# An attention and top-2 expert kernel: another form of the output norm, another order of weight loads, a 128-row last quarter

## The diff under test

The norm of `Z` is divided otherwise. Over eight steps VectorE takes statistics of `Z`, four token tiles a step, with `bn_stats`. In two further steps it turns them into the mean and the inverse deviation of all 32 tiles at once, with one Newton iteration of three rounds. In sixteen steps it then applies them, two tiles a step, with two fused passes and an addition of `beta`. The first weights (`w13`) are loaded three tiles ahead in place of two. The last quarter of the down product takes all 128 rows, and GpSimd clears rows 0 to 63 of that quarter of `gated_t` once.

```diff
-            with eng.Fori(0, B // 2) as i:
+            with eng.Fori(0, 2) as i:
                 for s in range(2, 6):
-                       (When(i, (s - 2) // 2, 2), s % 2))
+                       ("measure", When(i, s - 2, 4)))
+            for j in range(10, 12):                          # ("invert", j - 10)
+            with eng.Fori(0, 2) as i:                        # steps 12 to 19: ("settle first half", ...)
+            with eng.Fori(0, 2) as i:                        # steps 20 to 27: ("settle second half", ...)
+            with eng.Fori(0, 2) as i:                        # steps 28 to 35: None
...
@@ sync, tile
-                if has(2):
-                    w = at(2)
+                if has(3):
+                    w = at(3)
                     expert = sp.value_load(tex[0:1, bass.ds(w.number(), 1)], min_val=0, max_val=E_ - 1)
                     if not w.first:
                         sp.wait_ge(up_half_ready, w.two_before(2, 2))
                     sp.dma_start(w13_s[w.par]..., w13[bass.ds(expert, 1)]...)
+                if has(2):
+                    w = at(2)
+                    expert = sp.value_load(tex[0:1, bass.ds(w.number(), 1)], min_val=0, max_val=E_ - 1)
                     if not w.first:
                         sp.wait_ge(expert_out_ready, w.two_before(1, 1))
                     sp.dma_start(w2_s[w.par]..., w2t[bass.ds(expert, 1)]...)
...
@@ gpsimd
-                if settled and settled[1] == 0:
-                    tiles = bass.ds(settled[0].number() * 2, 2)
+                if also and also[0] in ("measure", "settle first half"):
+                    n = also[1] if also[0] == "measure" else When(also[1].turn + 2, also[1].r, 4)
+                    tiles = bass.ds(n.number() * 2, 2)
                     nc.gpsimd.tensor_tensor(X[:, tiles, :], X[:, tiles, :], XN[:, tiles, :], ALU.add)
+            pool.wait_ge(weighed, 4 * B)
+            for i in range(2):
+                nc.gpsimd.memset(gated_t[i][0:IR, 3, :], 0.0).then_inc(gated_cleared, 1)
...
@@ vector
-            def settle(w, part):                             # 21 linked instructions over two steps
-                if part == 0:
-                    link(nc.vector.reduce_sum(mu, z, AXX))
-                    link(TS(mu, mu, 1.0 / C, None, ALU.mult))
-                    link(TT(z, z, wide(mu), ALU.subtract))
-                if part == 1:
-                    link(TT(norm_sq, z, z, ALU.mult))
-                    link(nc.vector.reduce_sum(a, norm_sq, AXX))
...
-                if part == 3:
-                    link(TT(z, z, wide(u), ALU.mult))
-                    link(TT(z, z, gam_b[:].unsqueeze(1).broadcast_to([P, 2, C]), ALU.mult))
-                    link(TT(z, z, bet_b[:].unsqueeze(1).broadcast_to([P, 2, C]), ALU.add))
-                    dve.wait_ge(x_plus_xn_ready, w.all(1, 1))
-                    link(TT(X[:, tiles, :], X[:, tiles, :], z, ALU.add))
+            def measure(n):
+                for k in range(4):
+                    at_tile = n.number() * 4 + k
+                    nc.vector.bn_stats(moments[:, bass.ds(at_tile, 1), :]..., Z[:, bass.ds(at_tile, 1), :]...)
+            def invert(part):
+                if part == 0:                                # moments of the two halves to mean and variance
+                    dve.wait_ge(measured, NT)
+                    link(...)                                # 7 instructions on 128x32
+                else:
+                    root(sv["a"], sv["y"], sv["u"], sv["v"], link)
+                    link(nc.vector.reciprocal(sv["rs"], sv["y"]))
+            def settle(n):
+                for k in range(2):
+                    STT(z[k], z[k], st["mean"][:, tile_of[k]], gam_b[:], ALU.subtract, ALU.mult)
+                dve.wait_ge(x_plus_xn_ready, n.all(1, 1))
+                TT(X[:, both, :], X[:, both, :], bet_b[:].unsqueeze(1).broadcast_to([P, 2, C]), ALU.add)
+                dve.wait_ge(settled, n.all(5, 3))
+                for k in range(2):
+                    STT(x_of, z[k], st["rs"][:, tile_of[k]], x_of, ALU.mult, ALU.add)
...
@@ tensor
+                    if w.zero:
+                        pe.wait_ge(gated_cleared, 2)
                     for q in range(4):
-                        k = slice(0, P) if q < IW else slice(IR, P)
-                        last = mm(OUT[:, 0, :], w2_s[w.par][k, q, :], gated_t[w.par][k, q, :],
+                        last = mm(OUT[:, 0, :], w2_s[w.par][:, q, :], gated_t[w.par][:, q, :],
```

More of the change, by code:

```diff
@@ L176, in build @@
         result = [v[:, 0].rearrange("p (s h) d -> p s (h d)", s=2)[:, :, 0:C] for v in values]
-        norm_sq, norm_small = values[0][:, 1].rearrange("p (s h) d -> p s (h d)", s=2)[:, :, 0:C], [sb(f"norm_small{i}", [P, 2]) for i in range(5)]
+        moments = rest[:].rearrange("p a t -> p (a t)")[:, 0:NT * 6].rearrange("p (t f) -> p t f", f=6)
         EARLY = ctx.enter_context(nc.psum_tensor("EARLY", [P, 4, T], F32))
@@ L213, in build @@
         rrms_ready, slot_rows_step = sem("rrms_ready"), sem("slot_rows_step")
-        ranks_copied, norm_step, results_in = sem("ranks_copied"), sem("norm_step"), [sem(f"results_in{c}") for c in range(ENDS)]
+        ranks_copied, measured, settled, results_in = sem("ranks_copied"), sem("measured"), sem("settled"), [sem(f"results_in{c}") for c in range(ENDS)]
         selection_ready, ranks_counted, gap_ready, gap_exp_ready = sem("selection_ready"), sem("ranks_counted"), sem("gap_ready"), sem("gap_exp_ready")
@@ L226, in build @@
         N_SHAPED = N_CONST + 13
+        gated_cleared = sem("gated_cleared")
         GATE_BANKS, UP_BANKS = [EARLY[:, 0:2, :], EARLY[:, 2:4, :]], [MAX_BANKS[:, i, :].rearrange("p (c t) -> p c t", c=2) for i in range(2)]
@@ L260, in tile_steps @@
                 do(lambda off: When((j + off) // 4, (j + off) % 4, 4), lambda off: 0 <= j + off < NM, None)
-            with eng.Fori(0, B // 2) as i:
+            with eng.Fori(0, 2) as i:
                 for s in range(2, 6):
                     do(lambda off: When(i + (s + off) // 4, (s + off) % 4, 4), lambda off: True,
-                       (When(i, (s - 2) // 2, 2), s % 2))
-            for j in range(2 * B + 2, NM + 1):
+                       ("measure", When(i, s - 2, 4)))
+            for j in range(10, 12):
+                do(lambda off: When((j + off) // 4, (j + off) % 4, 4), lambda off: True, ("invert", j - 10))
+            with eng.Fori(0, 2) as i:
+                for s in range(12, 16):
+                    do(lambda off: When(i + (s + off) // 4, (s + off) % 4, 4), lambda off: True,
+                       ("settle first half", When(i, s - 12, 4)))
+            with eng.Fori(0, 2) as i:
+                for s in range(20, 24):
+                    do(lambda off: When(i + (s + off) // 4, (s + off) % 4, 4), lambda off: True,
+                       ("settle second half", When(i + 2, s - 20, 4)))
+            with eng.Fori(0, 2) as i:
+                for s in range(28, 32):
+                    do(lambda off: When(i + (s + off) // 4, (s + off) % 4, 4), lambda off: True, None)
+            for j in range(36, NM + 1):
                 do(lambda off: When((j + off) // 4, (j + off) % 4, 4), lambda off: 0 <= j + off < NM, None)
@@ L346, in _, with tile @@
             sp.wait_ge(scattered, 16 * 2 * NT)
-            def tile(at, has, settled):
+            def tile(at, has, also):
                 if has(3):
@@ L923, in do @@
                     rank(1)
-            N_LN = 21
-            def settle(w, part):
[L931 to L949, removed]
-                if part == 0:
-                    link(nc.vector.reduce_sum(mu, z, AXX))
-                    link(TS(mu, mu, 1.0 / C, None, ALU.mult))
-                    link(TT(z, z, wide(mu), ALU.subtract))
-                if part == 1:
-                    link(TT(norm_sq, z, z, ALU.mult))
-                    link(nc.vector.reduce_sum(a, norm_sq, AXX))
[L958 to L964, removed]
-                if part == 3:
-                    link(TT(z, z, wide(u), ALU.mult))
-                    link(TT(z, z, gam_b[:].unsqueeze(1).broadcast_to([P, 2, C]), ALU.mult))
-                    link(TT(z, z, bet_b[:].unsqueeze(1).broadcast_to([P, 2, C]), ALU.add))
-                    dve.wait_ge(x_plus_xn_ready, w.all(1, 1))
-                    link(TT(X[:, tiles, :], X[:, tiles, :], z, ALU.add))
@@ new lines, in measure @@
+            def measure(n):
+                for k in range(4):
+                    at_tile = n.number() * 4 + k
+                    nc.vector.bn_stats(moments[:, bass.ds(at_tile, 1), :].rearrange("p o f -> p (o f)"),
+                                       Z[:, bass.ds(at_tile, 1), :].rearrange("p o c -> p (o c)")).then_inc(measured, 1)
+            def invert(part):
+                if part == 0:
+                    dve.wait_ge(measured, NT)
+                    link(TT(sv["mean"], moments[:, :, 1], moments[:, :, 4], ALU.add))
+                    link(TS(sv["mean"], sv["mean"], 0.5, None, ALU.mult))
```

(31 more changed lines are left out.)

## The computation

```python
x  = L0_attn_x                                # (16, 256, 128) f32: B, T, C
xn = layernorm(x)                             # eps 1e-5, no scale
# attention, 16 heads of 8, causal, key and query masks
Q, K, V = relu(xn @ W + b) for each of q, k, v
out  = softmax(mask(Q K^T / sqrt(8))) * query_mask @ V  +  xn
attn = gamma * (out - mean) / sqrt(mean((out - mean)**2) + 1e-8) + beta
# experts: 8 of them, width 448, the best 2 for each of the 4096 tokens
h    = rms_weight * xn * rsqrt(mean(xn * xn) + 1e-6)
top_w, top_i = top_k(softmax(h @ gate_w^T), 2);  top_w /= sum(top_w)
moe  = sum over the two of  top_w * (silu(h @ w1^T) * (h @ w3^T)) @ w2^T
return x + attn + (xn + moe)
```

## The kernel as it stood

| | before |
|---|---|
| median of 3 runs | 702.22 us (695.72 to 703.25) |
| profiled execution | 699.19 us, span 697.0 us |
| mean granted TensorE clock | 0.907 |
| PE, DVE, ACT, POOL busy, share of the span | 68%, 69%, 35%, 40% |
| expert steps, 440 to 640 us: PE busy in each 40 us | 37.97, 36.70, 35.45, 35.38, 37.02 us |
| the same, DVE busy | 32.81, 33.76, 34.60, 34.51, 34.26 us |
| landing of one tile's first weights (448 KB), median | 3.6 us |

### Profiler output for the unedited kernel

One profiled execution on the slowest core, in us unless ns is written; L12 is line 12 of the kernel. 1 busy time (PEld: TensorE's weight loads), 2 busy tenths in 40 slices (PEclk: granted clock), 3 DMA queues, 4 the chain that ended last, 5 costly groups with the idle time before them and its releaser, 6 DMA issues.

```text
span 697.0 us, 13395 instructions
## 1 busy us (share of the span) xinstructions
PE 476.0 (68%) x4297; PEld 338.7 (49%) x4297; DVE 478.5 (69%) x967; ACT 244.4 (35%) x514; POOL 276.4 (40%) x319
## 2 busy tenths in 40 slices
PE   0001076366887788688887777989899899899930
PEld 0000075144554455455554545767667667767720
DVE  5999998357576655365556623688888888888515
ACT  0046433023454544454444571222222222222200
POOL 7126771033322644254555350433433443344330
PEclk9999999998778988798888998999999999999985
DMA  5008999845333554355455013555464554554539
GB/s 144 9 0 98 138 66 51 196 100 113 80 63 93 143 123 124 92 120 120 119 126 142 22 53 127 168 170 164 137 167 148 145 166 145 157 154 150 160 104 292
DMA packets 105087, 85.22 MB, mean 122 GB/s; under 512 B 18733, under 2 KB 91762, under 8 KB 105042
## 3 DMA queue, kind: packets, MB, share of 16 engines
q1 hardware_dynamic: 100498, 75.22, 48.5%
q0 software_dynamic: 4544, 9.38, 4.1%
HBM read 52.65 MB, written 29.33 MB: 118 GB/s over the span
## 4 chain that ended last, share of the span: by engine, by line
PE 36%; DVE 33%; issue 11%; DMA 6%; POOL 5%; SPq 4%; ACT 3%; DVEq 2%; POOLq 0%; ACTq 0%
DVE row_max L789 7%; PE EARLY L1236 5%; PE MAX_BANKS L1069 4%; PE OUT L1105 4%; PE MAX_BANKS L1242 3%; PE OUT L1278 3%; PE MAX_BANKS L1057 3%; DVE XN L752 3%; PE EARLY L1081 2%; PE MISC L1145 2%; POOL y_tok L513 2%; DMA tmp<-in_w 2%; SPq L342 2%; DVE tmp L667 2%; PE OUT L1109 1%
## 5 line engine op out<-in xcount | busy, mean ns | idle before, releaser
L789 DVE TENSOR_REDUCE row_max<-MAX_BANKS 128x4 f32<-128x1024 f32 (+1 forms) x96 | 117.5, 1224 | 103.2 <-PE MAX_BANKS L1057 102.1
L1236 PE MATMUL EARLY<-tmp 128*128 128x256 f32 x312 | 87.4, 404 | 23.2 <-DVE tmp L1004 15.1
L1069 PE MATMUL MAX_BANKS<-k_ops,q_ops 51*128 51x256 bf16 (+1 forms) x512 | 47.0, 297 | 64.1 <-DVE row_max L789 55.3
L581 ACT ACTIVATE p<-EARLY 128x1024 f32<-128x1024 f32 x64 | 66.3, 1036 | 54.7 <-PE EARLY L1057 47.3
L513 POOL DMA_INDIRECT y_tok<-values,aux x78 | 76.4, 979 | 17.7 <-issue 15.4
L1278 PE MATMUL OUT<-p,tmp 128*128 128x256 f32 (+1 forms) x312 | 81.4, 392 | 0.0
L1236 PEld LDWEIGHTS EARLY<-tmp 128*128 128x128 f32 x312 | 55.0, 196 | 42.2 <-issue 30.5
L487 POOL DMA_INDIRECT slots<-tmp,slot x64 | 62.4, 975 | 17.9 <-issue 17.3
L1040 PE MATMUL EARLY<-ident,XN 128*128 128x128 f32 x32 | 7.8, 424 | 89.0 <-DVE XN L754 70.4
L1242 PE MATMUL MAX_BANKS<-tmp 128*128 128x256 f32 x234 | 66.5, 395 | 0.0
L511 POOL TENSOR_TENSOR tick<-zero 128x1 f32<-128x1 f32 x39 | 7.4, 190 | 146.6 <-DVE values L997 146.6
(11 more groups left out here) (208 smaller groups left out, 1010.1 us busy)
## 6 DMA issues: line engine op xcount, KB each, us to landing
tmp<-in_w SPq DMA_DIRECT2D x39, 448.0 KB, 3.6
tmp<-in_w2t SPq DMA_DIRECT2D x39, 256.0 KB, 2.7
scr_parts<-part SPq DMA_DIRECT2D x32, 192.0 KB
q_ops<-scr_parts SPq DMA_DIRECT2D x32, 192.0 KB
k_ops<-scr_parts SPq DMA_DIRECT2D x32, 192.0 KB
slots<-out_t SPq DMA_DIRECT2D x1, 5070.0 KB, 41.0
tmp<-slots SPq DMA_DIRECT2D x39, 130.0 KB, 2.7
scr_parts<-part SPq DMA_DIRECT2D x32, 128.0 KB
```

Source lines behind the costliest of these rows:

```text
L581: nc.scalar.activation(exp_early[g % 2][:], EARLY[:], ACT.Exp, scale=SCALE).then_inc(early_exp_ready, 1)
L789: nc.vector.reduce_max(top_of, MAX_BANKS[:].rearrange("p j (h k) -> p j h k", h=n), AXX).then_inc(maxima_ready, 1)
L1069: mm(banks[j][:, i, :], q[j][0:MROW, first + i, q0:q0 + P], k[j][0:MROW, first + i, 0:width], start=(i == 0), stop=False, skip_group_check ...
L1236: last = mm(GATE_BANKS[h][:, q, :], wt[:, 2 * h + q, :], tile_t[w.par], start=(q == 0), stop=True, skip_group_check=True)
```

## Forecast, written ahead of the run

The prediction took VectorE's norm chain, with late first weights, as the bound, and TensorE afterwards. Norm 27 us plus last quarter 8 us is 35 us, some 2 us come back: 702 - 33 = 669 us, 657 to 684 eight times in ten.

## Measured

Faster: a run takes 5.9% less time than it did.

The changed kernel takes 656.94 us (median of 4 runs, 655.24 to 658.95), the kernel before 701.67 us with the runs made beside it (695.72 to 703.25). The ratio is 0.9411, 95% interval 0.9364 to 0.9458: 41 us or 5.9% less, with 38 to 45 us inside the interval.

What follows compares the result with a forecast made beforehand.

Steps and rivals of the forecast that it cites:

- The bound before: Expert steps: with a share of the norm 6.43 us, bound by VectorE's linked norm instructions; without it 5.58 us, TensorE's need.
- The new norm's size: VectorE's norm in the expert steps: sixteen applying steps at 1.6 us in place of three to five, measuring about 1 us.
- The norm's 27 us: 32 expert steps: VectorE falls under TensorE's 5.58 us, so 32 x (6.43 - 5.58) = 27 us go; earlier weights keep loads off.
- The last quarter's 8 us: Down products and gate products behind them: dropping the 64-row form saves 39 x 0.4 = 16 us, half counted, 8 us.
- The 2 us that were to come back: Some 2 us of the saving lost again in the two inverting steps and in stray waits.
- The way to the other side: Applying steps: fused passes held behind GpSimd, loads late, steps above 6.4 us, kernel 710 us; slower by over 1% 0.02.

## Looking back

### Why the prediction was right, and which term was off

The prediction was 669 us, 657 to 684 us eight times in ten; the median of 656.94 us lies at the lower edge of that range.

The main cause of the 41 us is that VectorE's in-order queue was the bound in the 32 steps that carried the old output norm, and no longer is. With only the old norm put back and the two other parts of the change left in, the kernel took 689.76 us beside 695.12 us for the kernel before on the same chip: a ratio of 0.9937, 0.6 of the 5.9 points. With no norm on VectorE at all the ratio to the kernel before was 0.9416, the changed kernel's is 0.9411. The other two parts turn that opening into its full size; as long as VectorE binds, both together bring only these 4 us.

- **The bound before.** The prediction said that a step with a share of the norm takes 6.43 us because of VectorE, and one without it 5.58 us because of TensorE. This was right. With the old norm put back and TensorE needing only 5.19 us, a step still took 6.42 us on average. A pair of 6.99 and 5.59 us was filled by 2.3 us of expert work, 4.41 or 2.99 us of norm, and 0.3 us of gap.
- **The new norm's size.** The prediction put an applying step at 1.6 us and it has 2.19 us by durations: the fused passes take 393 and 441 ns and not 300. A measuring step is 1.11 us, where about 1 was said. Both leave VectorE under TensorE's step, and with no norm on VectorE at all the ratio was the same, so the miss cost nothing that could be measured.
- **The norm's 27 us.** The prediction booked 32 x (6.43 - 5.58) = 27 us for the norm, with the earlier weights as its condition. With the new norm alone the kernel took 677.94 us in place of 695.12, 17 us less, because the loop of the first weights then binds. With the new norm and the earlier weights, and only the 64-row quarter put back, the ratio was 0.9643, or 25 us less than before, near those 27. The condition was right but had no price: with the first weights alone put back to two tiles ahead the kernel took 673.12 us, 20 us more by the ratios. The loop from one step's gate products over the next load to the next gate products then took 5.69 us on average, against 5.19 us of TensorE.
- **The last quarter's 8 us: the term that was mis-sized.** The prediction found 16 us (39 x 0.4) and booked half, as part of the excess might be latency. With the 64 rows put back alone the kernel took 670.71 us, 16 us more than the changed kernel by the ratios, and both excesses returned in each step: 1.92 in place of 1.73 us for the down products and 1.06 in place of 0.86 us for the gate products behind them. The whole of it was real. The Trainium skill states in TensorEngine Tiling, Key Properties, that changing the tiling mode drains TensorE. The trace is in keeping with it, with 0.19 us more in the group that holds the 64-row product and 0.20 us more in the group behind it, but it does not show a drain as such. With that term in full the sum is 27 + 16 - 2 = 41 us, inside the measured 38 to 45 us and 661 us in place of 669; the median is another 4 us lower, and no run says why.
- **The 2 us that were to come back.** They were booked for the two inverting steps and stray waits. The chain after shows 0.4 us at the inverting steps and no other wait of TensorE from 440 to 620 us.
- **The way to the other side.** It was that the fused passes would be held behind GpSimd's instructions and keep VectorE over 6.4 us. Some were held, as VectorE's queue in one step of the changed kernel shows; unheld, the last line is 0.61 us:

```profile
508.48 0.61 DVE L972 SCALAR_TENSOR_TENSOR Z<-Z,st_mean,gam_b 128x128 f32 x2
509.00 0.42 DVE L975 TENSOR_TENSOR X<-X,bet_b 128x256 f32 x1
509.54 1.37 DVE L979 SCALAR_TENSOR_TENSOR X<-Z,st_rs,X  x2
```

  From 493 to 535 us the norm of a step occupied the queue for 1.7 to 2.8 us beside some 2.3 us of expert work, at most 5.1 us where TensorE takes 5.19. The room was just enough, and TensorE waited nowhere in the applying steps.
- **The clock.** The sum had no term for it. Before, a gap of 1.76 us of TensorE was followed by a granted clock of 0.55 for 3.4 us, and the mean over 440 to 620 us was 0.97; after, it is 1.00. What this gave back was not measured by itself.

How the old norm's 3.7 us a step divide into work and waits between its links is settled only roughly. With 128 independent passes added to the changed kernel, which bring the norm's busy time on VectorE to some 95 us where the old norm has 103, it took 673.91 us, 14 us more than the changed kernel; putting the old norm back cost 5.3 points, 37 us. Candidates for the 23 us between them are the 8 us less of work, the spacing of linked instructions, the uneven steps of a pair, and TensorE's lower clock (0.97 against 1.00 over 440 to 620 us). No run took these apart.

### What to carry to other kernels

In a software pipeline of equal steps, price each engine's queue and each load loop for one step, and take the longest; gains of parts under the longest do not add, and here putting three parts back one at a time cost 37, 20 and 16 us, 73 in all, for a change of 41. Judge an in-order queue by the time it is occupied between two recurring instructions, gaps between linked ones included, and not by its busy share. When a bound is taken away, look up the next two, because a wait that shows 3.5 us today can be the 20 us bound of tomorrow.

### What the runs showed of the hardware

- **Busy share did not tell which engine bound.** From 500 to 520 us VectorE was busy for 17.33 us with the old norm put back, where it set the pace, and for 18.50 us in the changed kernel, where TensorE had no gap. The Trainium skill, in Perfetto Trace Analysis, Identifying the Most-Contended Engine, says to find the bottleneck engine by occupancy and calls it, for the Vector engine, a fair measure of nearness to the roofline also. Here it was not enough, and the chain and the waits decided.
- **Tiny VectorE instructions were held until a GpSimd instruction ended.** With the old norm put back, the same kind of 128x2 instruction took 0.16 us with GpSimd idle and 0.66 and 0.63 us beside it. The first of the next two fences is VectorE's queue, the second GpSimd's:

```profile
529.79 0.16 DVE L955 SCALAR_TENSOR_TENSOR norm_small<-norm_small 128x2 f32<-128x2 f32 x1
...
521.01 0.66 DVE L955 SCALAR_TENSOR_TENSOR norm_small<-norm_small 128x2 f32<-128x2 f32 x1
521.71 0.63 DVE L956 SCALAR_TENSOR_TENSOR norm_small<-norm_small 128x2 f32<-128x2 f32 x1
```

```profile
520.59 0.97 POOL L517 DMA_INDIRECT y_tok<-values,aux  x1 [0.30 <-issue]
521.58 0.74 POOL L509 TENSOR_TENSOR X<-X,XN  x1
```

The held ones end 0.11 and 0.02 us after GpSimd's. The Trainium skill, in SBUF — State Buffer, Who interferes with whom, says that a VectorE instruction with two SBUF inputs contends with a GpSimd one that reads SBUF. The second pair agrees with it. The first is less plain, since other passes with two inputs kept their 0.42 us beside the same kind of GpSimd instruction (at 527.81 and 528.27 us, under one from 527.58 to 528.55).

- **A 64-row product among 128-row ones cost 0.39 us a step** and saved none: a product instruction of 256 columns takes 428 ns with 64 rows and 379 ns with 128 rows in the kernel before, and the four gate products behind take 1.06 us where they take 0.86 without the 64-row product in front.
